# Half bursts on alternating bank pairs, and a reordered part ahead of the unit loop, in a kernel of three attention layers

**Trace summary.** One profiled execution on the slowest core, in us unless ns is written; L12 is line 12 of the kernel. 1 busy time (PEld: TensorE's weight loads), 2 busy tenths in 40 slices (PEclk: granted clock), 3 DMA queues, 4 the chain that ended last, 5 costly groups with the idle time before them and its releaser, 6 DMA issues. The chain is left out here.

```text
span 2828.2 us, 68938 instructions
## 1 busy us (share of the span) xinstructions
PE 2531.1 (89%) x25182; PEld 1337.3 (47%) x25182; DVE 2037.2 (72%) x2355; ACT 1610.2 (57%) x2858; POOL 1726.9 (61%) x1148
## 2 busy tenths in 40 slices
PE   3699999999998999999999999989969999996989
PEld 1244444444444444444444444444434444443986
DVE  5787878878787877878787787878446766763434
ACT  1366666666666666666666666666735555553202
POOL 3277767777776777777777777768853333332230
PEclk8699999999999999999999999999989999998989
DMA  4011111111111111111111111111103333435422
GB/s 171 23 24 25 24 24 43 28 25 24 25 24 25 38 28 30 24 25 24 25 37 26 33 24 24 24 25 33 30 1 64 71 70 76 76 72 117 102 68 119
DMA packets 211833, 125.32 MB, mean 44 GB/s; under 512 B 149696, under 2 KB 182464, under 8 KB 211136
## 3 DMA queue, kind: packets, MB, share of 16 engines
q1 hardware_dynamic: 211520, 120.94, 18.1%
HBM read 28.33 MB, written 8.39 MB: 13 GB/s over the span
## 5 line engine op out<-in xcount | busy, mean ns | idle before, releaser
L437 POOL TENSOR_TENSOR pair_sum<-probs 128x1024 f32<-128x1024 f32 x512 | 1212.4, 2368 | 555.7 <-ACT probs L511 555.7
L511 ACT ACTIVATE probs<-ring_ps 128x512 f32<-128x512 f32 x2048 | 1112.1, 600 | 603.3 <-PE ring_ps L704 599.0
L849 DVE TENSOR_REDUCE part_max<-quad_ps 128x4 f32<-128x2048 f32 x512 | 1169.6, 2284 | 228.4 <-PE quad_ps L694 223.5
L704 PE MATMUL ring_ps<-q_stack,k_stack 97*128 97x256 f16 x4096 | 643.9, 278 | 7.7 <-ACT probs L511 5.9
L716 PE MATMUL avs_ps<-probs,v_keys 128*32 128x256 f32 x8224 | 561.6, 391 | 2.2 <-POOL pair_sum L437 2.2
L704 PEld LDWEIGHTS ring_ps<-q_stack,k_stack 97*128 97x128 f16 x4096 | 306.7, 98 | 391.1 <-issue 222.8
L694 PE MATMUL quad_ps<-k_high,q_high 32*128 32x512 f16 x2048 | 209.0, 398 | 131.8 <-DVE part_max L849 92.0
L721 PE MATMUL avs_ps<-pair_sum,ones 128*32 128x256 f32 x4112 | 321.1, 384 | 0.0
L1206 POOL TENSOR_TENSOR prob_part<-prob,prob_part 128x1024 f16<-128x1024 f32 x64 | 136.2, 2127 | 296.0 <-ACT prob_part L1260 296.0
L716 PEld LDWEIGHTS avs_ps<-probs,v_keys 128*32 128x32 f32 x8224 | 216.8, 110 | 205.7 <-issue 104.0
L1356 PE MATMUL s_ps<-hs_part,qs 128*128 128x512 f16 x768 | 179.0, 384 | 22.4 <-DVE X L1439 11.8
(11 more groups left out here) (260 smaller groups left out, 3345.2 us busy)
## 6 DMA issues: line engine op xcount, KB each, us to landing
q_stack<-q_high SPq DMA_DIRECT2D x256, 64.0 KB, 2.0
k_stack<-k_high SPq DMA_DIRECT2D x256, 64.0 KB, 2.0
style<-style_in SPq DMA_DIRECT2D x16, 1024.0 KB, 10.6
X<-x_in SPq DMA_DIRECT2D x8, 1024.0 KB, 15.7
q_stack<-q_low SPq DMA_DIRECT2D x128, 64.0 KB, 2.0
k_stack<-k_low SPq DMA_DIRECT2D x128, 64.0 KB, 2.0
out<-X SPq DMA_DIRECT2D x8, 1024.0 KB, 4.0
probs<-w_in SPq DMA_DIRECT2D x2, 1024.0 KB, 8.9
```

The lines of the kernel that those rows point to most:

```text
L437: nc.gpsimd.tensor_tensor(pair_sum[step % 2][:], probs_of[:, :, 0:QUARTER], probs_of[:, :, QUARTER:2 * QUARTER], ALU.add).then_inc(add_don ...
L511: nc.scalar.activation(probs[step % 4][:, g, :], bank_of(s, step, g, is_last(u)), ACT.Exp, scale=HEAD_SCALE).then_inc(act_free, 1)
L704: last = nc.tensor.matmul(out[:, kb * QUARTER:(kb + 1) * QUARTER], k_stack[s][0:MAX_ROW + 1, g, j * P:(j + 1) * P], q_stack[s][0:MAX_ROW + ...
L849: nc.vector.reduce_max(part_max[:, :, i, half], quad_ps[:], AX.X).then_inc(quad_free, 1)
```

**Old kernel.**

| What | Value |
|---|---|
| Median of 3 runs | 2827.42 us (2820.01 to 2832.22) |
| The profiled execution's own time | 2829.96 us |
| Its span | 2828.2 us |
| Busy TensorE | 2531.1 us, 89% |
| Busy VectorE / ScalarE / GpSimd | 72% / 57% / 61% |
| TensorE from 60 to 70 us | 4.45 us busy, granted clock 0.50 |
| TensorE from 120 to 130 us | 10.00 us busy, granted clock 1.00 |
| Wait of bursts (PE quad_ps) for reductions, 0 to 112 us | 36.9 us in 13 waits |
| Row of maxima by DMA, issue to landing | 1.9 us |

**Computes.**

```python
h = _group_norm(x.reshape(b, c, n), gn_gamma, gn_beta)       # 32 groups, n = 1024
qkv = einsum('oc,bcn->bon', w_qkv, h) + b_qkv[None, :, None]
q, k, v = split(qkv, 3, axis=1)                              # each b, 8, 32, n
attn = softmax(einsum('bhdi,bhdj->bhij', q, k) * scale, axis=-1)
out = einsum('bhij,bhdj->bhid', attn, v)
x = einsum('oc,bcn->bon', w_out, out) + b_out[None, :, None] + x
```

**Modification.** Bursts ahead of the loop are done as two half bursts, each of two heads and two banks, and VectorE reduces each pair by itself. Q and K are projected in the order Q half 0, K half 0, Q half 1, K half 1. V and the output biases are projected between bursts, as are the second image's statistics. For the first image VectorE makes h_full and one of the two low parts, GpSimd the other; ScalarE and GpSimd split the second layer's weights. GpSimd's memsets of constants come behind both chains of group norm coefficients, and the key row of group 0 behind the low parts of group 0. The loop's instructions stay.

```diff
-FIRST_RING = ("G", "Q", "Q", "K", "K", "V", "V", "G", "Q", "Q", "K", "K", "T")
-FIRST_QK_BURSTS = {3: 0, 6: 1, 9: 2, 12: 3}
+FIRST_RING = ("G", "Q", "K", "Q", "K", "V", "V", "G", "Q", "K", "Q", "K", "T")
+FIRST_QK = ((0, 0), (1, 0), (0, 1), (1, 1))
+FIRST_QK_BURSTS = {7: 0, 9: 1, 11: 2, 13: 3}
+FIRST_V_BURSTS = {1: 0, 2: 1}
+FIRST_STATS_BURST = 3
+FIRST_BIAS_BURST = 5
...
 # GpSimd
             nc.gpsimd.memset(gn["power"][:], -0.5).then_inc(zero_made, 1)
+            square_stats(0)
+            for _ in pool_coefficients(nc, pool, gn, 0, 1):
+                pass
+            pool.wait_ge(first_full, 1)
+            split_h(0, 0)
+            pool.wait_ge(next_copied, 1)
+            nc.gpsimd.tensor_tensor(W2[:, 1], w_full[1], W1[:, 1], ALU.subtract).then_inc(next_split, 1)
+            square_stats(1)
+            for _ in pool_coefficients(nc, pool, gn, 1, 6):
+                pass
...
-            square_stats(0)
-            for _ in pool_coefficients(nc, pool, gn, 0, 1):
-                pass
-            for k in range(CB):
-                split_h(0, k)
...
 # ScalarE
             for k in range(CB):
-                for part in range(2):
-                    norm(0, 0, k, part)
+                nc.scalar.activation(h_part[0][:, k, :], X[:, 0, k, :], ACT.Identity, scale=gn["small"][:, 4, k:k + 1],
+                                     bias=gn["small"][:, 5, k:k + 1]).then_inc(h_made, 1)
...
+            for i in range(2 * IH):
+                high_first(0, i)
+            act.wait_ge(w_loaded[1], 16)
+            nc.scalar.copy(W1[:, 1], w_full[1]).then_inc(next_copied, 1)
+            for half in range(IH):
+                take_v(ring_ps[:, (5 + half) % RING, :], 5 + half + 1, 0, half)
+            act.wait_ge(stacked, 16 * STACK_DMAS)
+            for i in range(2 * IH):
+                high_first(1, i)
...
 # TensorE
+            def half_burst(s, n, pair, before):
+                i, half = divmod(n, IH)
+                if before > 0:
+                    pe.wait_ge(quad_free, before)
+                for g in (2 * pair, 2 * pair + 1):
+                    at = slice(g * D, (g + 1) * D)
+                    last = nc.tensor.matmul(quad_ps[:, g, :], q_high[s][at, i * P:(i + 1) * P],
+                                            k_high[s][at, half * HALF:(half + 1) * HALF], start=True, stop=True)
+                last.then_inc(quad_full, 1)
+            def first_burst(count, s, n):
+                for pair in range(2):
+                    half_burst(s, n, pair, 2 * count + pair - 1)
...
             for i in range(2 * IH):
-                project(wait_first(1 + i), 0, (WQ, WK)[i // IH], i % IH)
-            for half in range(IH):
-                project_v(wait_first(5 + half), 0, 0, half)
-            group_stats(wait_first(7), 1)
-            pe.wait_ge(high_made, 2 * IH)
+                project_first(0, i)
+            pe.wait_ge(high_made, 2)
             for n in range(BURSTS):
-                burst(n, 0, n)
+                if n == 1:
+                    pe.wait_ge(high_made, 2 * IH)
+                first_burst(n, 0, n)
+                if n in FIRST_V_BURSTS:
+                    project_v(wait_first(5 + FIRST_V_BURSTS[n]), 0, 0, FIRST_V_BURSTS[n])
+                if n == FIRST_STATS_BURST:
+                    group_stats(wait_first(7), 1)
+                if n == FIRST_BIAS_BURST:
...
                 if n in FIRST_QK_BURSTS:
-                    i = FIRST_QK_BURSTS[n]
-                    project(wait_first(8 + i), 0, (WQ, WK)[i // IH] + P, i % IH)
+                    project_first(1, FIRST_QK_BURSTS[n])
             transpose_max(wait_first(12), 0)
             pe.wait_ge(high_made, 4 * IH)
             for n in range(STEPS - BURST_STEP):
-                burst(BURSTS + n, 1, n)
+                first_burst(BURSTS + n, 1, n)
...
 # VectorE
+            def reduce_first(count, n):
+                i, half = divmod(n, IH)
+                for pair in range(2):
+                    dve.wait_ge(quad_full, 2 * count + pair + 1)
+                    nc.vector.reduce_max(part_max[:, 2 * pair:2 * pair + 2, i, half],
+                                         quad_ps[:, 2 * pair:2 * pair + 2, :], AX.X).then_inc(quad_free, 1)
...
-            key_row(0)
+            dve.wait_ge(gn["link"], CHAIN_LINKS)
+            for k in range(CB):
+                nc.vector.tensor_scalar(h_full[:, k, :], X[:, 0, k, :], gn["small"][:, 4, k:k + 1],
+                                        gn["small"][:, 5, k:k + 1], ALU.mult, ALU.add).then_inc(first_full, 1)
+            dve.wait_ge(first_full, CB)
+            dve.wait_ge(h_made, CB)
+            nc.vector.tensor_tensor(h_part[1][:, 1, :], h_full[:, 1, :], h_part[0][:, 1, :],
+                                    ALU.subtract).then_inc(h_split, 1)
...
             for i in range(2 * IH):
                 low_first(0, i)
-            dve.wait_ge(x_loaded[1], 16)
-            stats(1, 1)
...
+            key_row(0)
...
             for n in range(BURSTS):
-                reduce_burst(n + 1, n)
+                reduce_first(n, n)
+                if n == FIRST_STATS_BURST - 3:
+                    dve.wait_ge(x_loaded[1], 16)
+                    stats(1, 1)
+                    take_norm(0)
...
                 if n in FIRST_QK_BURSTS:
                     low_first(1, FIRST_QK_BURSTS[n])
...
             for n in range(STEPS - BURST_STEP):
-                reduce_burst(BURSTS + n + 1, n, 1 if n == 0 else None)
-            split_weights(1)
...
+                reduce_first(BURSTS + n, n)
```

More of the change, by code:

```diff
@@ L204, in burst_of @@
     return (s, step - BURST_STEP) if step >= BURST_STEP else (1 - s, step + STEPS - BURST_STEP)
-BURSTS_FIRST = BURSTS + (STEPS - BURST_STEP)
+BURSTS_FIRST = 2 * (BURSTS + (STEPS - BURST_STEP))
 def mha_channel_stats(nc, dve, gn, X, b, chunk):
@@ L304, in multi_head_layers @@
         w_split = sem("w_split")
+        next_copied, next_split = sem("next_copied"), sem("next_split")
+        first_full = sem("first_full")
         bias_split = sem("bias_split")
@@ L457, in _ @@
             nc.gpsimd.memset(gn["power"][:], -0.5).then_inc(zero_made, 1)
+            square_stats(0)
[8 more added lines that the diff above has]
+                pass
+            nc.gpsimd.memset(v_keys[1][:], 0.0).then_inc(zero_made, 1)
             nc.gpsimd.memset(probs[2][:], 1.0).then_inc(zero_made, 1)
             nc.gpsimd.memset(probs[3][:], 1.0).then_inc(zero_made, 1)
-            nc.gpsimd.memset(v_keys[1][:], 0.0).then_inc(zero_made, 1)
             for i in range(2):
@@ L466, in _ @@
             nc.gpsimd.memset(credit[:, 2:3], 0.0).then_inc(att_made, 1)
-            square_stats(0)
-            for _ in pool_coefficients(nc, pool, gn, 0, 1):
-                pass
-            for k in range(CB):
-                split_h(0, k)
-            square_stats(1)
-            for _ in pool_coefficients(nc, pool, gn, 1, 6):
-                pass
             def unit(u):
@@ L554, in _, with high_first @@
             for k in range(CB):
-                for part in range(2):
-                    norm(0, 0, k, part)
+                nc.scalar.activation(h_part[0][:, k, :], X[:, 0, k, :], ACT.Identity, scale=gn["small"][:, 4, k:k + 1],
+                                     bias=gn["small"][:, 5, k:k + 1]).then_inc(h_made, 1)
             act.wait_ge(vec_loaded, 16)
-            act.wait_ge(zero_made, 6)
             bias = [[vec[:, 0, BQ, s:s + 1], vec[:, 0, BK, s:s + 1]] for s in range(NG)]
[L560 to L567, removed]
-                    for half in range(IH):
-                        take_v(ring_ps[:, (5 + half) % RING, :], 5 + half + 1, 0, half)
+            def high_first(s, i):
+                first, (k, half) = (1 if s == 0 else 8) + i, FIRST_QK[i]
+                high(ring_ps[:, first % RING, :], first + 1, (q_high[s], k_high[s])[k], bias[s][k], half)
+            for i in range(2 * IH):
[7 more added lines that the diff above has]
+                high_first(1, i)
             def unit(u):
@@ L733, in attend_before, with project_first @@
                 attend(s % NG, step)
-            pe.wait_ge(const_made, 1)
-            pe.wait_ge(zero_made, 6)
+            def half_burst(s, n, pair, before):
[10 more added lines that the diff above has]
+                    half_burst(s, n, pair, 2 * count + pair - 1)
+            def project_first(s, i):
+                k, half = FIRST_QK[i]
+                project(wait_first((1 if s == 0 else 8) + i), 0, (WQ, WK)[k] + s * P, half)
             group_stats(wait_first(0), 0)
@@ L740, in _ @@
             for i in range(2 * IH):
-                project(wait_first(1 + i), 0, (WQ, WK)[i // IH], i % IH)
-            for half in range(IH):
-                project_v(wait_first(5 + half), 0, 0, half)
-            group_stats(wait_first(7), 1)
-            pe.wait_ge(high_made, 2 * IH)
-            for n in range(BURSTS):
-                burst(n, 0, n)
+                project_first(0, i)
```

(57 more changed lines are left out.)

**After the run.** Run time stayed within half a per cent, down by 0.49%.

The changed kernel takes 2811.12 us (median of 5 runs, 2808.42 to 2817.01) against 2824.57 us of the kernel before in the same comparison: 13.5 us less, a ratio of 0.9951 with a 95% interval of 0.9933 to 0.9969. In a second comparison the same kernel took 2808.57 us against 2828.19 us, ratio 0.9939 (0.9918 to 0.9960).

The account below looks back on a forecast made before the run. The DMA queue's wait for the row of maxima was to set the loop's start: last low part near 83 us, 15.1 us to issue, some 2.5 us to land, near 100.6 instead of 110.63 us; hence 2817 us, range 2807 to 2825.

Parts of the forecast that it names:

- The front: Ahead of the bursts: Q's first projection near 22.1 us instead of 26.99, first reduction at 36.3 us instead of 40.11.
- A burst: Ahead of the unit loop: alternating bank pairs hide 0.72 us of idle VectorE, so about 2.35 us instead of 3.01.
- Each projection of group 1: Between bursts: each of four starts 0.6 us later behind a second half burst, idle about 1.7 us instead of 1.08.
- its faster way: Projections ahead of the loop: TensorE, denser, runs them at 2.4 GHz; some 8 us of idle go, about 2809 us.
- First reduction to last low part: Burst stretch: fourteen bursts 32.9 us plus statistics, V projection, waits and group 1's projections, 47 us, ending near 83 us.
- The queue: Behind the last low part: 15.1 us to issue the row of maxima, some 2.5 us to land; loop near 100.6 us.
- The loop itself is unchanged, so all 10 us should reach the end: From loop start to end: no change in time, so the 10 us earlier start gives 2817 us.
- The way to the slower side: Bursts: half reductions cost 1.9 us each, 3.8 us a burst; loop starts near 121 us, time 2838 us.

**Why the prediction was right in its path and too low in its gain.**

The main cause of the outcome: the loop starts 9.4 us earlier, at 101.20 us instead of 110.63 us, because the work that VectorE and TensorE did behind the last low part of K shrank below what the DMA queue needs there. From the end of that low part to the start of the loop it was 24.8 us (85.84 to 110.63 us) and is 17.9 us (83.35 to 101.20 us), which is the queue's time. That is 6.9 of the 9.4 us; the other 2.5 us are the earlier low part. That the queue then holds the start was shown by projecting group 1 two bursts earlier, with the work unchanged: the wait of 4.73 us for the row of maxima vanished and the loop started at 94.64 us.

Step by step, of a forecast of 2817 us (2807 to 2825) against the measured 2811.12 us. About half of the 5.9 us between them lies in the base: the forecast set out from 2827.42 us for the kernel before, which took 2824.57 us in the comparison. The gain was forecast as 10 us and measured as 13.5 us.

- The front was to bring the first projection to 22.1 us and the first reduction to 36.3 us. They came at 22.77 and 37.65 us. In the profiled execution the term was 1.3 us too small. Four more traces with the same new front have the first reduction at 36.06 to 36.73 us, so most of this is the execution and not the code: the first projections ran at 1.2 GHz until 28.27 us in it, and until 26.41 us where the first reduction came at 36.73 us.
- A burst was to take 2.35 us with its 0.72 us of waiting hidden. Two took 4.61 us. Right.
- Each projection of group 1 was to cost 1.7 us of idle time, being started behind a second half burst. The four cost 1.89, 1.34, 1.83 and 1.41 us. The two short ones belong to K: the first matmuls of their projections ran at 2.4 GHz, with starts 0.23 us apart instead of 0.43 us. That is a part of what the forecast named as its faster way, and brought about 0.9 us. In a second trace of the same kernel the two for K cost 1.78 and 1.75 us.
- First reduction to last low part: 47 us forecast, 45.7 us measured, so that the last low part came at 83.35 us where 83 us was forecast. Two errors of 1.3 us cancelled, which is luck.
- The queue was to set the start of the loop, near 100.6 us. It did, at 101.20 us: 15.89 us from the low part to the issue of the row, with one pair of copies slower (1.97 for 1.22 us), where 15.1 us were forecast, and 1.96 us to the start of the loop, where 2.5 us were. These two also cancelled in part.
- "The loop itself is unchanged, so all 10 us should reach the end" is the step that missed. The earlier start did reach the end, but the loop's time isn't fixed by its code: from the first to the last scores it took 1962.0 us before and 1954.2 us after, with equal busy time on VectorE, ScalarE and GpSimd and a granted clock of 0.98 against 0.99. A term of zero stood where the traces have -7.8 us, and the medians about -4 us. The medians alone don't prove the 4 us, as the first comparison's interval, 8.8 to 18.9 us of gain, includes 9.4 us; the second comparison's, 11.3 to 23.2 us, doesn't. What differs in the traces is the time that TensorE spent at 1.2 GHz in the loop, 64.2 us before and 49.5 us after; apart from the loop's first few microseconds it fell to that clock only at one of the 14 waits of 2.3 to 3.1 us that TensorE has in the loop. With a delay put in the changed kernel that moved the loop's start back to 111.01 us, the time was 2825.63 us, so nothing shows the shorter loop to be a lasting gain of the new code.
- The way to the slower side, half reductions of 1.9 us through fixed costs, didn't come: one took 1.15 us (4.61 us for four).

How the parts act was not forecast. In the kernel before, moving the weights and biases away from the tail, alone, moved the loop's start by 8.0 us, and half bursts alone by 6.2 us; some 1.1 us of each are an earlier first projection of group 1 in those executions, which leaves 6.8 and 5.0 us. Both with the new front moved it by 9.4 us, since the queue then ends last. In the changed kernel, giving the half bursts up again moved the start by only 0.5 us, 1.5 us at an equal front.

The page "DMA: Bandwidth & Descriptors" of the Trainium skill, section "Anatomy of one DMA", puts about 2 us of fixed cost on a DMA, whatever its size, for the path issued from GpSimd. The row of maxima, 8 KB issued from SyncE's queue, took 1.8 us from issue to landing, so the trace comes close to it on another path.

**What to carry to other kernels.**

When a serial part is shortened on two engines, look for the chain beside it that was hidden: here a queue of 24 copies and one row, some 17 to 18 us behind the last operand, took over as soon as the engines were done first. Making that last operand earlier moved it. Another lever is the order of the queue: the row that the loop waited for had its values at 88.97 us and was issued at 99.24 us, behind copies that, by the code, the first scores don't wait for. No run here tried to issue it earlier. Parts of a change that each help alone need not add, so measure them alone and together, and compare a common event ahead of them in each trace (here the first reduction), as executions of the same front differed by up to 1.6 us. And with an effect of 10 us in 2,800 us, read the stage in the trace first: the rest of the program moved by several microseconds without any change to it.

**What the runs showed of the hardware.**

The loop's time varies with TensorE's granted clock from one execution to the next. Units of the same loop took 122.28 us at a mean granted clock of 1.00, 124.07 us at 0.99 and 125.28 us at 0.97. In eight traces every fall to 1.2 GHz in the loop came at a wait of TensorE of 2.3 to 3.1 us, at 9 to 13 of its 14 such waits. The times follow: 23 runs of the kernel before on one chip ranged from 2813.76 to 2831.77 us. The page "TensorE: Matmul & The Clock Gate" of the Trainium skill, section "What's actually happening", says that the window over which the gate looks at TensorE's activity runs freely and isn't reset by a kernel's start, so that the point at which the clock changes varies from run to run. The two traces of the changed kernel agree with it: the same loop has its falls at 10 of the 14 waits in one (1954.2 us) and at 9 in the other (1949.7 us), and behind the fourth wait the clock fell at 598.4 us in the first and not at all in the second.

A memset of one partition by 4096 f16 elements takes VectorE 3.47 us, with 0.91 us of idle time ahead of it: as much as three half reductions of 128 partitions by 1024 elements, 1.15 us each.
